# Self attention with the scores and the max pass in 64-row tiles of TensorE

**Trace summary.** One profiled execution on the slowest core, in us unless ns is written; L12 is line 12 of the kernel. 1 busy time (PEld: TensorE's weight loads), 2 busy tenths in 40 slices (PEclk: granted clock), 3 DMA queues, 4 the chain that ended last, 5 costly groups with the idle time before them and its releaser, 6 DMA issues. The chain is left out here.

```text
span 1649.7 us, 25567 instructions
## 1 busy us (share of the span) xinstructions
PE 1338.3 (81%) x7901; PEld 758.5 (46%) x7901; DVE 1063.1 (64%) x2109; ACT 876.5 (53%) x1483; POOL 209.5 (13%) x353
## 2 busy tenths in 40 slices
PE   5689999999996557779989999979515668874885
PEld 1223333333334223558878888864214323343663
DVE  5578888888865457653347575745989557744547
ACT  3346777777775246566566767635612336543232
POOL 0000000000000011010020202004651010022400
PEclk9579999999998779979999999989857769996887
DMA  8301000100000421113234444400000331104001
GB/s 297 114 20 37 31 29 29 35 32 29 30 10 1 127 72 66 39 65 102 72 120 141 140 140 140 140 27 1 0 0 1 96 80 53 47 14 151 1 0 64
DMA packets 72151, 106.92 MB, mean 65 GB/s; under 512 B 19337, under 2 KB 45322, under 8 KB 71570
## 3 DMA queue, kind: packets, MB, share of 16 engines
q1 hardware_dynamic: 71698, 105.03, 19.7%
q0 software_dynamic: 384, 1.05, 0.2%
HBM read 87.53 MB, written 18.25 MB: 64 GB/s over the span
## 5 line engine op out<-in xcount | busy, mean ns | idle before, releaser
L641 DVE TENSOR_REDUCE a_neg_max<-a_ps_max 128x1 f32<-128x1024 f32 x256 | 310.2, 1223 | 73.0 <-PE a_ps_max L544 63.3
L623 ACT ACTIVATE a_probs<-a_ps_score 128x512 f32<-128x512 f32 x512 | 277.8, 594 | 144.1 <-PE a_ps_score L562 143.7
L1545 PE MATMUL f_ps_h<-f_h_hi,f_w_hi 128*128 128x512 f32 x640 | 252.3, 394 | 8.3 <-DVE f_w_lo L1536 4.4
L1545 PE MATMUL f_ps_h<-f_h_lo,f_w_hi 128*128 128x512 f32 x640 | 250.6, 392 | 0.0
L544 PE MATMUL a_ps_max<-a_k_stack,a_q_stack 96*128 96x512 bf16 x512 | 159.4, 394 | 11.2 <-DMA a_k_stack<-k_parts 9.4
L573 PE MATMUL a_ps_out<-a_probs,a_values 128*32 128x256 f32 x2048 | 164.3, 393 | 0.4 <-ACT a_probs L623 0.4
L562 PE MATMUL a_ps_score<-a_q_stack,a_k_stack 98*128 98x512 bf16 x512 | 156.6, 385 | 4.3 <-DMA a_q_stack<-a_max_rows 4.1
L1536 DVE TENSOR_TENSOR f_w_lo<-w_raw,f_w_hi 128x1024 fp32r<-128x1024 f32 (+1 forms) x96 | 111.7, 1166 | 51.3 <-ACT f_w_hi L1531 51.2
L1545 PEld LDWEIGHTS f_ps_h<-f_h_hi,f_w_hi 128*128 128x128 f32 x640 | 121.2, 189 | 37.8 <-DVE f_w_lo L1536 4.8
L1545 PEld LDWEIGHTS f_ps_h<-f_h_lo,f_w_hi 128*128 128x128 f32 x640 | 121.3, 190 | 24.7
L1752 DVE TENSOR_TENSOR f_h_lo<-f_h_full,f_h_hi 128x512 fp32r<-128x512 f32 x64 | 44.2, 691 | 88.4 <-ACT f_h_hi L1668 87.8
(11 more groups left out here) (337 smaller groups left out, 2226.8 us busy)
## 6 DMA issues: line engine op xcount, KB each, us to landing
w_raw<-in_ffn_units SPq DMA_DIRECT2D x80, 512.0 KB, 3.3
qx_parts<-p_split_parts SPq DMA_DIRECT2D x32, 192.0 KB, 2.3
w_raw<-in_ffn_w SPq DMA_DIRECT2D x16, 256.0 KB, 2.6
wmat<-in_wmat SPq DMA_DIRECT2D x1, 3584.0 KB, 15.0
q_parts<-ps_split_parts SPq DMA_DIRECT2D x8, 384.0 KB
k_parts<-ps_split_parts SPq DMA_DIRECT2D x8, 384.0 KB, 2.7
a_q_stack<-q_parts SPq DMA_DIRECT2D x32, 96.0 KB
a_k_stack<-k_parts SPq DMA_DIRECT2D x32, 96.0 KB
```

The lines of the kernel that those rows point to most:

```text
L623: act.activation(probs[:, e, h * CH:(h + 1) * CH], pscore[:, h, :], ACT.Exp).then_inc(exp_done, 1)
L641: dve.tensor_reduce(neg_max[:, n.ring(), m:m + 1], pm[:, m % 2, :], AX_X, ALU.max, negate=True).then_inc(max_done, 1)
L1545: mm = pe.matmul(out, w[:, slot, wcols], x, start=(first and n == 0), stop=(last and n == len(pairs) - 1))
```

**Timings so far.**

- time, median of 3 runs: 1653.85 us (1650.75 to 1656.09)
- span of the profiled execution: 1649.7 us
- matmuls of the max pass and the scores of this stage: from 73.8 to 495.5 us of the span
- PE busy, whole span: 1338.3 us (81%)
- DVE busy, whole span: 1063.1 us (64%)
- ACT busy, whole span: 876.5 us (53%)
- 280 to 360 us: PE, DVE, ACT busy: 80.00, 67.06, 56.16 us of 80
- 280 to 360 us: granted TensorE clock: 1.00

**Reference program.**

```python
def _L0_attn_ref(x, basis_q, phase_q, amp_q, ...):
    NUM_HEADS = 16
    ...
    q = split_heads(holo_linear(x, basis_q, phase_q, amp_q))
    k = split_heads(holo_linear(x, basis_k, phase_k, amp_k))
    v = split_heads(holo_linear(x, basis_v, phase_v, amp_v))
    attn = jnp.einsum('bhqd,bhkd->bhqk', q, k) * scale
    attn = jax.nn.softmax(attn, axis=-1)
    out = jnp.einsum('bhqk,bhkd->bhqd', attn, v)
    out = out.transpose(0, 2, 1, 3).reshape(Bsz, Ls, C)
    return holo_linear(out, basis_o, phase_o, amp_o)
```

**Change tried.** The stacks become four. In q_pairs and k_pairs a 64-row tile holds the four products of the first two parts; the same 64 rows are loaded twice, at partitions 0 and 64. In q_rest and k_rest two products (32 rows) and two rows of maxima lie at partitions 0 and again at 64. A score half is a 64-row matmul and then a 34-row one that adds to it; half 0 uses the array's rows from 0, half 1 those from 64. The max pass uses the four products alone, one 64-row matmul for each half. In each tile the order is: both halves of the pairs, both of the rest, both of the max unit. The scores get three PSUM banks in a ring, in which the two transposes of a slot take their turn. The values products go in pairs, after every second tile; the max pass runs five tiles ahead. Maxima are split before their transpose, ScalarE copies both transposes out of PSUM, and the last multiplication goes to GpSimd. A slot has 16 loads where it had 6.

```diff
--- before.py
+++ after.py
@@ -447,35 +447,61 @@
+STACK_A, STACK_B = 4 * DH, 2 * DH + 2
+ROW_B = 2 * DH
+TURN_UNITS = ["S00", "S01", "S10", "S11", "S20", "S21", "OUT", "S30", "S31", "S40", "S41", "MAX",
+              "S50", "S51", "S60", "S61", "S70", "S71"]
+
+
+def load_slot(sp, n, G, q_a, k_a, q_b, k_b, ready):
+
+    r = n.ring()
+    q = G.q_dram.rearrange("t b (h d) c -> t (b h) d c", d=DH)
+    k = G.k_dram.rearrange("t b (h d) c -> t (b h) d c", d=DH)
+    for half in range(2):
+        for t in range(2):
+            row = 64 * half + 32 * t
+            one = q[t:t + 1, n.times(1)]
+            sp.dma_start(q_a[row:row + 32, r, :], one.broadcast_to([2, DH, S])).then_inc(ready[r], 16)
+            sp.dma_start(k_a[row:row + 32, r, :], k[0:2, n.times(1)]).then_inc(ready[r], 16)
+        for row, qp, kp in ((64 * half, 0, 2), (64 * half + DH, 2, 0)):
+            sp.dma_start(q_b[row:row + DH, r, :], q[qp, n.times(1)]).then_inc(ready[r], 16)
+            sp.dma_start(k_b[row:row + DH, r, :], k[kp, n.times(1)]).then_inc(ready[r], 16)
+
+
+SLOT_LOADS = 16
...
 def stage_attention(nc, G, tag):
 
     NKT = S // P
     EB = 4
-    ROWS = PROD + 2
-    HALF = NKT // 2
-    STEP_O, STEP_M = 2, 4
+    LEAD = 5
     with ExitStack() as st:
         sem, sb, psum = makers(nc, st, tag)
-        q_stack = sb("q_stack", [P, 4, S], BF16)
-        k_stack = sb("k_stack", [P, 4, S], BF16)
+        q_a, k_a = sb("q_pairs", [P, 4, S], BF16), sb("k_pairs", [P, 4, S], BF16)
+        q_b, k_b = sb("q_rest", [P, 4, S], BF16), sb("k_rest", [P, 4, S], BF16)
...
-        probs = sb("probs", [P, EB, S], F32)
+        probs = G.AT[:].rearrange("p k (e s) -> p (k e) s", s=S)
...
-        pscore = psum("ps_score", [P, 2, CH], F32)
+        ring = psum("ps_ring", [P, 3, CH], F32)
...
-            n, m = (s + 1, t + HALF) if t < HALF else (s + 2, t - HALF)
+            n, m = (s + 1, t + LEAD) if t < NKT - LEAD else (s + 2, t - (NKT - LEAD))
...
+        def bank(unit):
+            return TURN_UNITS.index(unit) % 3
+
+        def wait_bank(pe, s, unit):
+
+            at = TURN_UNITS.index(unit) - 3
+            owner = s + at // 18
+            before = TURN_UNITS[at % 18]
+            if before == "OUT" and owner.known() and owner.c == 0 or before == "MAX" and owner.known() and owner.c + 1 == SLOTS:
+                before = TURN_UNITS[at % 18 - 3]
+            if owner.known() and owner.c < 0:
+                return
+            if before == "OUT":
+                pe.wait_ge(out_copied, owner.times(1))
+            elif before == "MAX":
+                pe.wait_ge(row_done, owner.times(1, 2))
+            else:
+                pe.wait_ge(exp_done, owner.times(2 * NKT, 2 * int(before[1]) + int(before[2]) + 1))
...
-            def rows(n):
+            def row(n):
 
                 r = n.ring()
                 sp.wait_ge(row_done, n.times(1, 1))
-                for part in range(2):
-                    sp.dma_start(q_stack[PROD + part:PROD + part + 1, r, :],
-                                 max_rows[:, r, part, :]).then_inc(rows_in[r], 16)
+                for half in range(2):
+                    row = 64 * half + ROW_B
+                    sp.dma_start(q_b[row:row + 2, r, :], max_rows[:, r, :]).then_inc(rows_in[r], 16)
+
+            def load(n):
+                load_slot(sp, n, G, q_a, k_a, q_b, k_b, ready)
 
             def slot(s):
                 if s.c + 1 < SLOTS or not s.known():
-                    rows(s + 1)
+                    row(s + 1)
                 if s.c + 4 < SLOTS or not s.known():
                     sp.wait_ge(pv_done, s.times(NKT, NKT))
                     load(s + 4)
 
-            def load(n):
-                r = n.ring()
-                load_queries(sp, n, q_stack[:, r, :], G.q_dram, ready[r])
-                load_keys(sp, n, k_stack[:, r, :], G.k_dram, ready[r])
-
-            for n in range(4):
+            for n in range(2):
                 load(Slot(0, n))
-            sp.wait_ge(rows_set, 1)
-            rows(Slot(0, 0))
+            row(Slot(0, 0))
+            for n in range(2, 4):
+                load(Slot(0, n))
             run_slots(sp, 0, SLOTS - 1, 0, SLOTS - 5, slot)
...
+            def normalise(s):
+
+                par = s.ring(2)
+                pool.wait_ge(recip, s.times(1, 1))
+                dst = G.A[:, :, head_cols(s)].rearrange("p (j h) d -> p h j d", h=2)
+                inv = inv_sum[:, par].rearrange("p (h j o) -> p h j o", h=2, o=1).broadcast_to([P, 2, 4, DH])
+                pool.tensor_tensor(dst, out_t[:, par, :, 0:DH].rearrange("p (h j) d -> p h j d", h=2), inv,
+                                   ALU.mult).then_inc(filed, 1)
...
+            def tile(half, stack, rows):
+                return stack[64 * half:64 * half + rows]
+
+            def keys(stack, n, a, z):
...
+            def max_half(n, m, h):
+                return pe.matmul(pm[:, m % 2, h * CH:(h + 1) * CH], tile(h, keys(q_a, n, m * P, (m + 1) * P), STACK_A),
+                                 tile(h, keys(k_a, n, h * CH, (h + 1) * CH), STACK_A), start=True, stop=True)
+
+            def pairs(s, t, h):
+                pe.matmul(ring[:, bank(f"S{t}{h}"), :], tile(h, keys(k_a, s, t * P, (t + 1) * P), STACK_A),
+                          tile(h, keys(q_a, s, h * CH, (h + 1) * CH), STACK_A), start=True, stop=False)
+
+            def remainder(s, t, h):
+                pe.matmul(ring[:, bank(f"S{t}{h}"), :], tile(h, keys(k_b, s, t * P, (t + 1) * P), STACK_B),
+                          tile(h, keys(q_b, s, h * CH, (h + 1) * CH), STACK_B),
+                          start=False, stop=True).then_inc(score_made, 1)
+
+            def scores(s, t):
+
+                more = ahead_of(s, t)
+                if t == 0:
+                    pe.wait_ge(rows_in[s.ring()], s.turn(32, 32))
                 for h in range(2):
-                    mm = pe.matmul(pm[:, m % 2, h * CH:(h + 1) * CH], q_stack[0:PROD, r, m * P:(m + 1) * P],
-                                   k_stack[0:PROD, r, h * CH:(h + 1) * CH], start=True, stop=True)
-                mm.then_inc(max_made, 1)
-
-            def max_turn(n, index):
-
-                pe.wait_ge(max_done, n.times(NKT, NKT))
-                if index is not None:
-                    pe.wait_ge(misc_done, index)
-                pe.transpose(pmisc[0:TPB, 0:P], neg_max[:, n.ring(), :], G.ident[:]).then_inc(misc_made, 1)
-
-            def score(s, t, h):
-
-                r = s.ring()
-                g = 2 * t + h
-                if g == 0:
-                    pe.wait_ge(rows_in[r], s.turn(32, 32))
-                wait(pe, exp_done, pos(s, (2 * NKT, g - 1)))
-                pe.matmul(pscore[:, h, :], k_stack[0:ROWS, r, t * P:(t + 1) * P], q_stack[0:ROWS, r, h * CH:(h + 1) * CH],
-                          start=True, stop=True).then_inc(score_made, 1)
+                    wait_bank(pe, s, f"S{t}{h}")
+                    pairs(s, t, h)
+                for h in range(2):
+                    remainder(s, t, h)
+                if more:
+                    max_ready(*more)
+                    for h in range(2):
+                        max_half(*more, h).then_inc(max_made, 1)
+
+            def max_turn(n):
+
+                pe.wait_ge(part_done, n.times(1, 1))
+                pe.transpose(ring[0:2 * TPB, 2, 0:P // 2].bitcast(BF16), max_parts[:, n.ring()].rearrange("p a t -> p (a t)"),
+                             ident_b[:]).then_inc(max_turned, 1)
...
+            def slot(s):
+                known = s.known()
+                for t in range(NKT):
+                    scores(s, t)
+                    if t == 0 and not (known and s.c == 0):
+                        pv(s + -1, NKT - 2)
+                        pv(s + -1, NKT - 1)
+                    if t == 2 and not (known and s.c == 0):
+                        out_turn(s + -1)
+                    if t >= 2 and t % 2 == 0:
+                        pv(s, t - 2)
+                        pv(s, t - 1)
+                    if t == 4 and (not known or s.c + 1 < SLOTS):
+                        wait_bank(pe, s, "MAX")
+                        max_turn(s + 1)
...
+            def exponentials(s, t):
+                for h in range(2):
+                    act.wait_ge(score_made, s.times(2 * NKT, 2 * t + h + 1))
+                    if h == 0:
+                        wait(act, pv_done, pos(s, (NKT, t + 1 - EB)))
+                    act.activation(probs[:, t % EB, h * CH:(h + 1) * CH], ring[:, bank(f"S{t}{h}"), :],
+                                   ACT.Exp).then_inc(exp_done, 1)
...
+            def copy_out(s):
+                act.wait_ge(out_turned, s.times(1, 1))
+                wait(act, filed, pos(s, (1, -1)))
+                act.activation(out_t[:, s.ring(2)], ring[:, bank("OUT"), 0:2 * P].rearrange("p (g c) -> p g c", c=VW)[:, :, 0:DH + 1],
+                               ACT.Copy).then_inc(out_copied, 1)
+
+            def copy_row(n):
+                act.wait_ge(max_turned, n.times(1, 1))
```

(162 more changed lines are left out.)

**Estimate beforehand.** The SP queue was taken to bound the stage: a 14.6 us loop against 12.6 us a slot, +54 us over about 27 slots, about +8 at the start, -1 for slots without loads; +61 us, 1714 us, range 1660 to 1738.

**After the run.** Run time went up by 11.3%.

| | before | after |
|---|---|---|
| time, median | 1654.97 us (4 runs) | 1844.10 us (4 runs, 1837.63 to 1845.09) |
| ratio, 95% interval | | 1.1128 (1.1091 to 1.1166), slower |
| span of the profiled execution | 1649.7 us | 1835.9 us |
| first to last scores of the stage | 92.1 to 495.5 us | 95.7 to 676.6 us |

The forecast had the right sign and about a third of the size: +61 us forecast, +189 us measured. Of the 186.2 us between the two spans, 3.6 lie ahead of the first scores (95.7 against 92.1) and 177.5 between the first and the last scores (580.9 against 403.4). The first matmul that works on the attention's result comes 12.1 us behind the last scores where it came 8.5 us behind, another 3.6. So the stage holds nearly all, and it is a matter of its slots.

What follows compares the result with a forecast made beforehand.

Steps and rivals of the forecast that it cites:

- The main cause of the outcome: SP queue of the attention stage: 16 loads a slot instead of 6, next row of maxima behind them, set the end.
- The loop: SP queue, each slot with loads: 2.1 + 10.0 + 2.5 = 14.6 us, 2.0 us over 12.6; about 27 slots, +54 us.
- The loads' term: SP queue, each slot: eight pairs of loads at 1.16 us are 9.3 us, with further gaps about 10.0 us.
- the sum: Whole kernel: +54 us for slots with loads, about +8 at the start, -1 for slots without loads; +61 us.
- The row's landing: Each slot, from the first issue of the row of maxima to the first score: 2.5 us, 1.4 of it issues.
- The time to the first load: Each slot: loads start only when the slot before is done, about 2.1 us into a slot.
- The estimate that TensorE's gain goes into a wait: Stage's tiles: odd tile's scores wait behind two values products; 3.1 us per two tiles, some 12.4 us a slot.
- The strongest way to the other side: Stage: faster load issues, no odd-tile wait, TensorE's 10.4 us a slot; 1583 us; faster by over 0.3% had chance 0.13.
- The ends of the stage: Start: loads of slots 2 and 3 ahead of the second row, about +8 us; few slots without loads, -1 us.

**Why the prediction was wrong, step by step.**

**The main cause of the outcome was named rightly.** The changed kernel is slower because its SP queue issues sixteen loads of queries and keys in a row, after the values product of the slot before and ahead of the row of maxima that the next scores wait for. With the row of maxima issued between the eighth and the ninth load, and nothing else moved, the kernel took 1681.71 us instead of 1844.10: 162 of the 189 us.

**The loop was mis-sized in two of its three terms.** The prediction had 2.1 us from a slot's first scores to the first load, 10.0 us of loads and 2.5 us from the row's issue to the next scores, 14.6 us a slot. In the changed kernel these are 3.4, 10.0 and 5.2 us on average over 28 slots, 18.6 us a slot. The loads' term, scaled from a 32-row and a 16-row load that took 1.16 us together, was right. The missing 4.0 us on 28 slots are 111 us of the 128 us by which the sum fell short.

**The row's landing (2.5 us forecast, 5.2 measured) is the first term that failed.** It was taken from the first row of the stage in the kernel before, issued 8.5 us after the last load, when nothing stood in line. In the changed kernel the row is issued behind 768 KB of loads (8 x 64 and 8 x 32 KB), part of which is still on its way: up to 3 us after the row's issue 49 GB/s still flow, at a DMA share of 0.13. With the rows of the loaded tiles interleaved, so that the slowest dimension of a 64 KB load is 16 and not 2, the scores came 2.7 us behind the row's issue and the kernel took 1723.08 us (one run) instead of 1844.10. At the start of the stage, where 32 loads stood ahead of the second row, its scores came 7.6 us behind its issue in the changed kernel (112.52 to 120.08). The Trainium skill, page "DMA: Bandwidth & Descriptors", section "Why a DMA increments its semaphore by 16 and not by 1", says that a DMA uses the largest number of engines up to 16 that divides the slowest dimension of both access patterns. The trace agrees, as far as its share of 0.13 can say it: two of sixteen engines. That the row itself, two rows of 2 KB, lies on the same engines as the loads is not shown by itself; that it waited for them is.

**The time to the first load (2.1 us forecast, 3.4 measured) is the second.** The prediction took TensorE's work of that stretch at full clock, though it itself forecast a wait of TensorE in every slot. In the slot that starts at 305.33 us, behind a wait of 4.3 us, the granted clock is 0.56 over the first 3.4 us, and behind the next wait, of 4.4 us, it is 0.50 from the start; the values products that free the stacks run in just that stretch, so the slower clock lengthens the loop. With 18 matmuls put into the wait of 28 slots the clock was 1.00 behind it, the term was 2.1 us and the kernel took 1805.18 us (one run), 39 us less.

**The estimate that TensorE's gain goes into a wait held, a little too mildly.** The prediction had 3.1 us for two tiles and 12.4 us a slot. The pace of two tiles was 3.08 to 3.13 us, but with the slot's transposes a slot took 12.84 us, above the 12.69 of before. With the row between the loads and the loads interleaved, so that they use more engines, the kernel took 1667.46 us, still 1.0052 (1.0027 to 1.0077) of the kernel before. Its scores took 14.1 us longer than before, and of these 8.2 us lie in the first two slots (19.7 and 16.2 us where they took 15.0 and 12.7), since the second row of maxima still stood behind 32 loads there; 3.2 us are spread over the next 28 slots, and 2.7 us lie in the last two. TensorE has three passes of 0.22 us for a tile where it had four, ScalarE needs 1.08 us for a tile's exponentials, but every second tile's scores stand in program order behind two values products of 1.07 us together. With one values product after each tile as well, the kernel took 1641.44 us, 0.9904 (0.9887 to 0.9921) of the kernel before, with a slot of 12.0 us in the middle of the stage. That is where the change's gain was, and it is small: a tile then takes 1.33 us and up, and not the 1.2 us that TensorE needs.

**The strongest way to the other side, 1583 us with TensorE's 10.4 us a slot, was not reached.** Even with the row between the loads, the loads over more engines and one values product after each tile, the stage took 12.1 us a slot on average.

**The ends of the stage** were forecast at +8 for the first slot; it took 24.4 us (95.7 to 120.1), 9.4 more than the 15.0 us of the first slot before, so this term was near. Not forecast were 3.6 us ahead of the first scores, since sixteen loads and not six must land before the first max unit (80.0 against 73.8 us), and 3.6 us behind the last ones. Of these, 0.9 us lie ahead of the next stage's first matmul, where a copy and a multiplication on GpSimd now follow the transposes (4.9 us from the last scores and not 4.0). The other 2.7 lie in that stage's first matmuls, which ran at a granted clock of 0.50 (681.2 to 687.5 us), where those of the kernel before ran at 1.00 (499.3 to 503.0 us).

What stays open: the 162 and the 39 us overlap, since the wait and the clock go together, and they don't add up to a budget. Whether the 12.84 us would fall with a fourth PSUM bank in the ring wasn't tried, nor what the second row of maxima would give if it were issued between the 32 loads at the start of the stage.

**What to carry to other kernels.**

Where one queue carries both bulk loads and a small transfer that the next step waits for, count the loop through the queue (what frees the buffers, the issues, the line of data, the small transfer) before counting matmuls, and place the small transfer where its data comes ready, not behind the bulk. A landing time read when the queue was empty is a lower bound; behind loads on few engines take the bytes ahead of it at the rate that the trace shows. And a forecast of a wait on TensorE must also price the half clock behind it, above all if the work behind the wait closes the loop.

**What the runs showed of the hardware that was not expected.**

What was left of the 64 KB loads, whose slowest dimension was 2, moved at 49 GB/s and a DMA share of 0.13, as much as two of sixteen engines, in the idle stretch of the changed kernel. Merely interleaving rows, with the same 16 DMAs and bytes, brought the time from the row's issue to the scores from 5.2 to 2.7 us on average; the time for the 16 loads hardly changed (10.0 and 9.7 us). Behind 16 loads over few engines the row took twice as long as the 2.5 us of the first row of the kernel before, issued with nothing in line.

Issues on the SP queue cost by rows in the loop of the changed kernel: a load of 32 rows of 2 KB 0.64 to 0.68 us, one of 16 rows 0.32 to 0.37 us, with gaps of about 0.1 us. With interleaved rows the 32-row loads took 0.56 to 0.66 us and the 16-row ones up to 0.54 us.

Two 64-row halves in different row tiles ran in the time of one matmul: three pairs started 0.22 us apart (312.29, 312.51, 312.73 us), where two halves of 98 rows took 0.45 us in the kernel before. The Trainium skill, page "TensorE: Matmul & The Clock Gate", section "Part 3: Packing small matmuls — row/col tiling", says that matmuls in different row tiles run at the same time; the trace agrees. The same pair at half clock took 0.4 us (308.49 to 308.89 us).
